# Results of a pair weighed before they are turned, and turned by a transposing DMA instead of TensorE

## The chip, the cores and the metric

The kernel runs on one core of one Trainium2 chip. The metric is the device time of one execution in microseconds. Each of the core's engines (TensorE = PE, VectorE = DVE, ScalarE = ACT, GpSimd = POOL, SyncE = SP) works through its own instructions in order, and they meet only at semaphores. DMAs are issued from SP's queue and, the indirect ones, from POOL's.

## The reference, cut to what matters

```python
# x: (16, 256, 128); E = 8 experts, cap = 2 * 256 / 8 = 64 tokens per expert and row
def ffn(x, gate_w, w1, w2):
    probs = softmax(x @ gate_w)                          # (B, T, E)
    top_p, top_idx = top_k(transpose(probs, (0, 2, 1)), cap)
    xin = take_along_axis(x[:, None], top_idx[..., None], axis=2)
    h = gelu(einsum('BElC,ECH->BElH', xin, w1))          # H = 512
    y = einsum('BElH,EHC->BElC', h, w2) * top_p[..., None]
    return zeros((B, T, C)).at[b_idx, top_idx].add(y)
x = x + 0.5 * ffn(layernorm(x), ...)
x = x + attn(layernorm(x), ...)                          # projection, scan over T, projection, + z * D
x = x + 0.5 * ffn(layernorm(x), ...)
```

## The kernel before, in words

The batch of 16 rows is cut into four groups of four. A *phase* is one FFN on one group: phases 0 to 3 are the first FFN, 4 to 7 the second, with the attention-like part (`att_*`, eight blocks `a` of two rows) between them. A *unit* `n` is one expert of one phase (64 units), a *pair* `yp` two experts (32 pairs, four to a phase). Routing (scores, softmax, eight top-8 rounds `a_round` on DVE) is done for two phases at a time.

For a pair `k`, POOL fetches the chosen tokens by four indirect DMAs from rows in DRAM (`fetch`, L417), SP turns them with a transposing DMA into `xin` (`turn_in`, L292), and PE multiplies by `w1` in two halves per unit (`up(n, j)`, L1531). ACT applies the gelu (L647), PE multiplies by `w2` (`down(n, j)`, L1551) into one PSUM bank, `y_ps`, which all pairs share. There the result stands with channels in the partitions and slots along them:

- ACT copies the bank to `yt` (`y_copy`, L661), which frees it for the next pair.
- PE turns `yt` with four float32 transposes into the bank `turn_ps` (`turn_y`, L1563), so that slots stand in the partitions.
- DVE multiplies each slot by its weight (`y_weigh`, L1139) into `yf`; ACT makes the float16 high half (`y_high_copy`, L668), and DVE (L1146, phases 0 to 3 and the last pair) or POOL (L424) the low half, both in `ys`.
- PE adds the pair's rows to their tokens by products with one-hot matrices (`scatter`, L1573), sixteen per row of the batch, and DVE adds the sum to `x` (`x_update`, L1153).

The order of each engine's work, SP's and POOL's DMAs included, is written out by hand in one list per engine. PE's list has `turn_y` calls strewn among `up` and `down`. All four lists put off the scatter of a phase by one pair or more, but for phase 3 and phase 7.

Of the kernel before, what the change touches and what calls it, by code (L numbers as in the profile page):

```python
# [6 lines left out]
FP32 = mybir.dt.float32  # L7
# [3 lines left out]
ALU = mybir.AluOpType  # L11
# [22 lines left out]
def macaron_kernel(nc, x_d, w_in_d, b_in_d, log_a_d, b_vec_d, c_d, d_d, gate_d, w1_d, w2_d, out_d):  # L34
# [6 lines left out]

    B, T, C = x_d.shape
# [15 lines left out]
    RING = 4  # L58
    assert C == P and SLOTS == 256 and 2 * CAP == P and HC == 4 and NG == 4 and TH == 2 and E == 8
# [9 lines left out]
    ROUTED = [(0, 1), (2, 3), (4, 5), (6, 7)]  # L69

# [35 lines left out]
    with ctx:  # L106
# [11 lines left out]
        w2s = sb("w2s", [P, 2, E, HC, C], FP16)  # L118
# [60 lines left out]
        top_s = sb("top_s", [P, NG, PAIRS, GB])  # L179
# [5 lines left out]
        hs = sb("hs", [P, BUFS, 2, HC * SLOTS], FP16)  # L185
        yt = sb("yt", [P, 2, GB, 2, CAP])
        yf = sb("yf", [P, 2, GB, C])
        ys = sb("ys", [P, 2, GB, PAIRS, C], FP16)


        rows_d = [nc.dram_tensor(f"rows{p}", [GB * T, 2 * C], FP16, kind="Internal").ap() for p in range(NPH)]
# [3 lines left out]
        att_ps, turn_ps, y_ps = ps[:, ATT, :], ps[:, TURN, :], ps[:, Y, :]  # L195
        gate_sum, w_sums = ps[:, 0, 0:1], (ps[:, 1, 0:PAIRS], ps[:, 2, 0:PAIRS])

# [6 lines left out]
        def score_of(q):  # L204

            return ps[:, ATT, (q % 2) * GT * E:(q % 2 + 1) * GT * E]
# [13 lines left out]
        xn_high, xn_high_act, xn_ready_dve = sem("xn_high"), sem("xn_high_act"), sem("xn_ready_dve")  # L220
        rows_out = [sem(f"rows_out{k}") for k in range(NPH)]
# [5 lines left out]
        placed, topk_read, onehot_ready = sem("placed"), sem("topk_read"), sem("onehot_ready")  # L227
# [4 lines left out]
        y_turned, y_weighed, y_high, y_split = sem("y_turned"), sem("y_weighed"), sem("y_high"), sem("y_split")  # L232
        y_split_dve, scattered, x_updated, out_sent = sem("y_split_dve"), sem("scattered"), sem("x_updated"), sem("out_sent")
# [25 lines left out]
        def turned_uses(c):  # L259

            return (c - 4) // 2 + 1
# [7 lines left out]
        def _(sp):  # L269
# [25 lines left out]

            def x_write(g):
# [18 lines left out]
            for c in range(4):  # L315
                rows_write(c)
            turn_in(0)
            xn_turn_dma(4)
            rows_write(4)
            turn_in(1)  # L320
            xn_turn_dma(5)
            rows_write(5)
            turn_in(2)
            rows_write(6)
            xn_turn_dma(6)
            xn_turn_dma(7)
            rows_write(7)
            turn_in(3)
# [1770 lines left out]
```

## Time and profile before

| | us |
|---|---|
| median of 3 runs | 341.95 (341.66 to 344.87) |
| profiled execution | 342.11 |
| its span, first to last instruction | 340.3 |
| mean granted clock of TensorE | 0.995 of full |

The time is that of a whole execution, the span that of its instructions; the profile's numbers all belong to the one execution of 342.11 us.

### The profile page before, as it was taken

Reading aid. Unit: us, or ns where it says so; the run is one execution under the profiler, and the core shown is the slowest. Engines: PE = TensorE matmul, PEld = TensorE weight load, DVE = VectorE, ACT = ScalarE, POOL = GpSimd, SP = SyncE. Lnnn points to the kernel's source line nnn. Section 1 sums busy time; section 2 is a strip of 40 time slices with the busy share of each in tenths; the row PEclk is TensorE's granted clock in tenths of the full one; section 3 lists DMA queues with packets and bytes.
Section 4 is the critical chain, followed back from the end, with each engine's and each line's share of the span. In section 5 each row is a group of like instructions: output and inputs, shape, how many; then the busy total and the mean of one; then the engine's idle time right before and its main releaser. Section 6 shows DMA issues by size and latency. Waiting matters only on the chain.

```text
span 340.3 us, 6493 instructions
## 1 busy us (share of the span) xinstructions
PE 284.3 (84%) x2338; PEld 242.2 (71%) x2338; DVE 228.4 (67%) x819; ACT 159.6 (47%) x201; POOL 179.1 (53%) x181
## 2 busy tenths in 40 slices
PE   0240019988999999999997798999999999999994
PEld 0240007767878879798886577888888888888884
DVE  5959897878767788779399888788498470111213
ACT  1588404546642551555644213454853263365051
POOL 4700288787217877841020078888634787781140
PEclk9999999999999999999999989999999999999999
DMA  6984026973403345445300022588520363741022
GB/s 209 340 217 122 10 69 143 190 154 87 94 7 80 85 99 75 101 97 128 79 2 2 0 71 71 65 200 192 119 34 25 86 147 77 148 101 40 0 64 62
DMA packets 70495, 33.13 MB, mean 97 GB/s; under 512 B 49600, under 2 KB 66368, under 8 KB 70464
## 3 DMA queue, kind: packets, MB, share of 16 engines
q1 hardware_dynamic: 66368, 24.33, 31.5%
q0 software_dynamic: 4096, 8.40, 10.3%
q8 instruction: 18, 0.29, 0.3%
q14 instruction: 13, 0.11, 0.1%
HBM read 14.88 MB, written 6.29 MB: 62 GB/s over the span
## 4 chain that ended last, share of the span: by engine, by line
PE 72%; issue 9%; SPq 7%; POOL 4%; DMA 4%; ACT 2%; DVE 1%; DVEq 0%; POOLq 0%; ACTq 0%
PE ps L1551 30%; PE ps L1531 22%; PE ps L1573 7%; PE ps L1563 4%; SPq L309 4%; POOL fetched L417 3%; PE ps L1621 3%; PE ps L1622 2%; PE ps L1611 2%; DMA fetched<-rows,places 1%; DMA xin<-fetched 1%; ACT yt L661 1%; DMA rows<-xn 1%; SPq L310 1%; PE ps L1603 1%
## 5 line engine op out<-in xcount | busy, mean ns | idle before, releaser
L417 POOL DMA_INDIRECT fetched<-rows,places x128 | 130.8, 1022 | 90.9 <-DVE places L1099 56.6
L1551 PE MATMUL ps<-hf,w2f 128*128 128x256 f32 x512 | 130.5, 383 | 2.5 <-ACT yt L661 1.4
L1531 PE MATMUL ps<-xin,w1s 128*128 128x256 f16 x768 | 103.8, 277 | 11.4 <-DMA xin<-fetched 11.4
L647 ACT ACTIVATE hf<-ps,gelu_scale 128x1024 f32<-128x1024 f32 x64 | 71.1, 1113 | 75.5 <-PE ps L1531 59.9
L1551 PEld LDWEIGHTS ps<-hf,w2f 128*128 128x128 f32 x512 | 88.7, 190 | 13.2 <-ACT hf L647 2.1
L1531 PEld LDWEIGHTS ps<-xin,w1s 128*128 128x128 f16 x768 | 75.1, 99 | 31.9 <-DMA xin<-fetched 12.0
L1139 DVE TENSOR_TENSOR yf<-ps,top_s 128x512 f32<-128x512 f32 x32 | 22.0, 688 | 37.1 <-PE ps L1563 35.0
L661 ACT ACTIVATE yt<-ps,wide_scale 128x512 f32<-128x512 f32 x32 | 21.9, 684 | 32.8 <-PE ps L1551 32.8
L1573 PEld LDWEIGHTS ps<-ys,onehot 128*128 128x128 f16 x512 | 30.9, 98 | 4.6 <-issue 1.8
L1573 PE MATMUL ps<-ys,onehot 128*128 128x128 f16 x512 | 33.4, 219 | 0.6 <-DVE x L1153 0.5
L1109 DVE TENSOR_SCALAR onehot<-iota,idx_s 128x256 f16<-128x256 f16 x128 | 30.2, 317 | 5.0 <-PE ps L1573 4.9
L424 POOL TENSOR_TENSOR ys<-yf,ys 128x512 f16<-128x512 f32 x15 | 17.3, 1159 | 27.1 <-ACT ys L668 27.1
L1153 DVE SCALAR_TENSOR_TENSOR x<-ps,out_scale,x 128x512 f32<-128x512 f32 x16 | 11.9, 747 | 29.2 <-PE ps L1573 29.2
L668 ACT CAST ys<-yf 128x512 f16<-128x512 f32 x32 | 19.3, 617 | 23.1 <-PE ps L1573 14.5
L398 POOL TENSOR_TENSOR rstd<-var_eps,half_neg 128x4 f32<-128x4 f32 x16 | 16.8, 1050 | 11.9 <-DVE var_eps L952 11.5
L956 DVE TENSOR_SCALAR zf<-x,mv,rstd 128x128 f32<-128x128 f32 x64 | 19.6, 373 | 4.4 <-POOL rstd L398 4.1
L1563 PE MATMUL ps<-ident,yt 128*128 128x128 f32 x128 | 19.5, 275 | 2.2 <-ACT yt L661 2.1
L408 POOL TENSOR_TENSOR rstd_a<-var_eps_a,half_neg 128x4 f32<-128x4 f32 x8 | 8.6, 1072 | 19.3 <-DVE var_eps_a L952 19.2
L1563 PEld LDWEIGHTS ps<-ident,yt 128*128 128x128 f32 x128 | 15.0, 141 | 4.6 <-ACT yt L661 3.2
L608 ACT CAST xn<-zf 128x512 f16<-128x512 f32 x14 | 8.5, 618 | 17.0 <-DVE zf L956 16.9
L1621 PE MATMUL ps<-c_mat,hseq 128*128 128x128 f32 x64 | 13.7, 298 | 2.2 <-DVE hseq L1019 2.1
L945 DVE BATCH_NORM_STATS2 stats<-x 128x6 f32<-128x128 f32 x64 | 13.8, 277 | 1.3 <-DMA x<-in_L_attn_x_dram 1.3
(107 smaller groups left out, 281.2 us busy)
## 6 DMA issues: line engine op xcount, KB each, us to landing
rows<-xn SPq DMA_DIRECT2D x16, 256.0 KB, 3.3
w1f<-in_L_ffn_w_dram SPq DMA_DIRECT2D x2, 1024.0 KB, 9.1
fetched<-rows,places POOLq DMA_INDIRECT x128
x<-in_L_attn_x_dram SPq DMA_DIRECT2D x3, 512.0 KB, 8.1
out_dram<-x SPq DMA_DIRECT2D x3, 512.0 KB, 3.2
x<-in_L_attn_x_dram SPq DMA_DIRECT2D x2, 256.0 KB, 3.2
xin<-fetched SPq DMA_TRANSPOSE x32
out_dram<-x SPq DMA_DIRECT2D x2, 256.0 KB, 2.5
```

The costliest lines, as they stand in the source:

```text
L417: nc.gpsimd.indirect_dma_start(out=fetched[:, k % RING, b, :], out_offset=None, in_=rows_d[p], in_offset=bass.IndirectOffsetOnAxis(ap=plac ...
L647: nc.scalar.activation(hf[:, n % BUFS, :], ps[:, lo:lo + 2, :].rearrange("p a s -> p (a s)"), ACT.Gelu, scale=gelu_scale[:, :]).then_inc(g ...
L661: nc.scalar.activation(yt[:, yp % 2, :, :, :], y_ps.rearrange("p (a b s) -> p b a s", a=2, b=GB), ACT.Copy, scale=by).then_inc(y_copied, 1)
L668: nc.scalar.copy(ys[:, 0, :, yp % PAIRS, :], yf[:, yp % 2, :, :]).then_inc(y_high, 1)
L956: last = nc.vector.tensor_scalar(z[:, t, :], x[:, tiles.start + t, :], m[:, t, 0:1], r[:, t:t + 1], ALU.subtract, ALU.mult)
L1109: last = nc.vector.tensor_scalar(onehot[:, p % 3, b, q, :], iota[:, b * T:(b + 1) * T], idx_s[:, p % NG, q, b:b + 1], None, ALU.is_equal)
L1139: nc.vector.tensor_tensor(yf[:, yp % 2, :, :], turn_ps.rearrange("p (b c) -> p b c", b=GB), top_s[:, p % NG, i, :].unsqueeze(2).broadcast_ ...
L1531: last = nc.tensor.matmul(ps[:, 2 * (n % 2) + j, m * SLOTS:(m + 1) * SLOTS], w1s[:, a, e, k4 * P:(k4 + 1) * P], xin[:, n // 2 % RING, :, e ...
L1551: last = nc.tensor.matmul(dst, w2f[:, e, k4, :], hf[:, n % BUFS, slots], start=(k4 == 0), stop=(k4 == HC - 1))
L1563: last = nc.tensor.transpose(turn_ps[:, b * P:(b + 1) * P], yt[:, yp % 2, b, :, :].rearrange("p a s -> p (a s)"), ident[:, :])
L1573: last = nc.tensor.matmul(sum_of(sb_)[:, h * C:(h + 1) * C], onehot[:, p % 3, b, q, h * P:(h + 1) * P], ys[:, part, b, q, :], start=(b % 2 ...
L1621: nc.tensor.matmul(dst, hseq[:, rows], c_mat[:, :], start=True, stop=False)
```

## The change

Pairs 0 to 30 no longer pass through `yt`, TensorE and `turn_ps`. DVE reads the bank `y_ps` itself and multiplies it, channels in the partitions, by a tile that holds the pair's 256 weights in every partition. ACT and DVE or POOL split the product into halves in `yx` (two buffers), and SP turns both halves with one transposing DMA into `ys`. The weights go to DRAM when a routing is done (`weights_write`, four of them) and come back spread over all partitions (`weights_read`, one per pair, ring of four). Pair 31 still goes the old way, by `turn_last`. The unused `w2s` halves and their eight instructions are gone, `scores` uses another PSUM bank, a phase's `ys` has its own layout, and all lists of order are written anew: every engine's list differs.

```diff
+            def weights_write(r):
+                sp.wait_ge(top_found, r + 1)
+                sp.dma_start(weights_d[r], top[0:GB * E * len(ROUTED[r]), :]).then_inc(weights_out, 16)
+
+            def weights_read(k):
+                p, i = divmod(k, PAIRS)
+                r = routing_of(p)
+                lo = ROUTED[r].index(p) * GB * E
+                sp.wait_ge(weights_out, 16 * (r + 1))
+                if k >= W_RING:
+                    sp.wait_ge(y_weighed, k - W_RING + 1)
+                src = weights_d[r][lo:lo + GB * E, :].rearrange("(a b q o) s -> a b q (o s)", a=1, b=GB, q=PAIRS)[:, :, i, :]
+                sp.dma_start(w_all[:, k % W_RING, :, :], src.broadcast_to([P, GB, 2 * CAP])).then_inc(weights_in[k % W_RING], 16)
+
+            def turn_y(yp):
+                wait_results(sp.wait_ge, yp)
+                if yp >= PAIRS:
+                    sp.wait_ge(scattered, (yp // PAIRS) * GB)
+                sp.dma_start_transpose(out=ys[:, yp % PAIRS, :, :, :].rearrange("p a b c -> p (a b) c"),
+                                       in_=yx[:, yp % 2, :, :, :].rearrange("p a b s -> p (a b s)")).then_inc(y_back[yp % 2], 16)
...
             def y_high_copy(yp):
                 act.wait_ge(y_weighed, yp + 1)
-                if yp >= PAIRS:
+                if yp == LAST:
                     act.wait_ge(scattered, (yp // PAIRS) * GB)
-                nc.scalar.copy(ys[:, 0, :, yp % PAIRS, :], yf[:, yp % 2, :, :]).then_inc(y_high, 1)
+                elif yp >= 2:
+                    act.wait_ge(y_back[yp % 2], 16 * (yp // 2))
+                nc.scalar.copy(halves_of(yp)[:, 0, :, :], yf[:, yp % 2, :, :]).then_inc(y_high, 1)
...
             def y_weigh(yp):
-                dve.wait_ge(y_turned, yp + 1)
-                dve.wait_ge(topk_read, phases_placed(p))
+                if yp < LAST:
+                    dve.wait_ge(down_done, 2 * yp + 2)
+                    dve.wait_ge(weights_in[yp % W_RING], 16 * (yp // W_RING + 1))
+                else:
+                    dve.wait_ge(y_turned, 1)
                 if yp >= 2:
                     wait_results(dve.wait_ge, yp - 2)
-                nc.vector.tensor_tensor(yf[:, yp % 2, :, :], turn_ps.rearrange("p (b c) -> p b c", b=GB),
-                                        top_s[:, p % NG, i, :].unsqueeze(2).broadcast_to([P, GB, C]),
-                                        ALU.mult).then_inc(y_weighed, 1)
+                if yp < LAST:
+                    nc.vector.scalar_tensor_tensor(yf[:, yp % 2, :, :].rearrange("p b s -> p (b s)"), y_ps(yp),
+                                                   wide_scale[:, :] if wide(2 * yp) else Y_SCALE,
+                                                   w_all[:, yp % W_RING, :, :].rearrange("p b s -> p (b s)"),
+                                                   ALU.mult, ALU.mult).then_inc(y_weighed, 1)
...
             def down(n, j):
...
-                    if e % 2 == 0:
-                        hold(y_copied, n // 2)
-                dst = y_ps[:, (e % 2) * SLOTS:(e % 2 + 1) * SLOTS]
+                    if e % 2 == 0 and n >= 2:
+                        hold(y_weighed, n // 2)
+                dst = y_ps(n // 2).rearrange("p (b a s) -> p b a s", b=GB, a=2)[:, :, e % 2, :]
...
-            def turn_y(yp):
-                hold(y_copied, yp + 1)
-                turn_bank_free()
+            def turn_last():
+                hold(y_copied, 1)
+                hold(gelu_done, UNITS - 1)
                 for b in range(GB):
-                    last = nc.tensor.transpose(turn_ps[:, b * P:(b + 1) * P], yt[:, yp % 2, b, :, :].rearrange("p a s -> p (a s)"), ident[:, :])
+                    last = nc.tensor.transpose(last_ps[:, b * P:(b + 1) * P], yt[:, b, :], ident[:, :])
                 last.then_inc(y_turned, 1)
-                asked["y"] += 1
...
             def scatter(sb_):
                 p = sb_ // GB
                 hold(onehot_ready, sb_ + 1)
-                wait_results(hold, PAIRS * p + PAIRS - 1)
+                wait_turned(hold, PAIRS * p + PAIRS - 1)
```

The new lists, where the prediction speaks of them, read as follows.

```text
SP, early:     ... xn_turn_dma(5) weights_read(4) turn_in(2) turn_y(0) xn_turn_dma(6) rows_write(6)
               xn_turn_dma(7) rows_write(7) turn_in(3)
SP, at T:      turn_y(14) weights_write(2) turn_y(15) weights_read(16..19) turn_in(16)
               rows_write(12) xn_turn_dma(12) turn_in(17) xn_turn_dma(13) rows_write(13) turn_in(18)
PE, phase 2:   down(23,1) | up(25,0) scores(9) up(25,1) down(24,0) scores(10) up(26,0) down(24,1)
               up(26,1) down(25,0) up(27,0) down(25,1) | scatter(8)
PE, phase 5:   down(47,1) | up(48) up(49) down(48) down(49), both halves each | scatter(20)
PE, at T:      down(31,1) | turn_topk(2) att_turn(5) att_in_proj(5) scatter(12) scatter(13)
               att_out_proj(5) scatter(14) scatter(15) att_turn(6) att_in_proj(6) | up(32,0)
   before:     down(31,1) | turn_y(15) turn_topk(2) att_out_proj(4) scatter(12) scatter(13) att_turn(5)
               scatter(14) att_in_proj(5) scatter(15) att_out_proj(5) | up(32,0)
DVE, at T:     ... a_round(2,6) att_norm(5) y_weigh(15) a_round(2,7) y_low_part(15) topk_double(2)
               att_add(4) topk_spread(4) ...
PE, end:       up(63,0) up(63,1) down(62) down(63) turn_last scatter_first(28..31) scatter_last(28..31)
```

## Rows read from the trace of the kernel before

**Rows 1.** Page: busy time of the engines, share of the span, instructions.

```profile
PE 284.3 (84%) x2338; PEld 242.2 (71%) x2338; DVE 228.4 (67%) x819; ACT 159.6 (47%) x201; POOL 179.1 (53%) x181
```

**Rows 2.** Timeline around the first `turn_in`: its issue, and PE's start on what it brought.

```profile
47.15 1.34 SPq L292 DMA_TRANSPOSE xin<-fetched  x1
...
50.02 4.96 PE L1531 MATMUL ps<-xin,w1s 128*128 128x256 f16 x24 [11.13 <-DMA xin<-fetched]
```

**Rows 3.** PE's waits from 50 us on: line, releaser, us in total, times, longest.

```profile
PE ps L1531 <- DMA xin<-fetched: 11.4, 2, 11.1
...
PE ps L1563 <- ACT yt L661: 2.1, 3, 0.8
...
PE ps L1551 <- ACT yt L661: 1.4, 2, 1.0
```

**Rows 4.** Timeline of the end: the last scatter.

```profile
335.23 1.07 PE L1573 MATMUL ps<-ys,onehot 128*128 128x128 f16 x16 [0.15 <-DVE ys L1146]
```

**Rows 5.** Windows: length, PE, PEld, DVE, ACT, POOL busy, granted clock, DMA share, GB/s.

```profile
58.00:66.00 8.00, 7.50 (x70) 6.38 (x69) 6.64 (x19) 4.46 (x6) 6.67 (x7) 1.00 0.86 198
...
195.00:207.00 12.00, 10.18 (x102) 9.21 (x102) 10.16 (x40) 1.36 (x2) 9.10 (x9) 0.88 0.22 56
...
215.00:225.00 10.00, 10.00 (x76) 8.60 (x74) 8.21 (x26) 5.14 (x8) 8.49 (x9) 1.00 0.94 173
```

**Rows 6.** Groups by line: busy us, mean ns, then idle time before them and releaser.

```profile
L1139 DVE TENSOR_TENSOR yf<-ps,top_s 128x512 f32<-128x512 f32 x32 | 22.0, 688 | 37.1 <-PE ps L1563 35.0 <-issue 1.5 <-DVE ranked L1070 0.2
L661 ACT ACTIVATE yt<-ps,wide_scale 128x512 f32<-128x512 f32 x32 | 21.9, 684 | 32.8 <-PE ps L1551 32.8
...
L1563 PE MATMUL ps<-ident,yt 128*128 128x128 f32 x128 | 19.5, 275 | 2.2 <-ACT yt L661 2.1
...
L668 ACT CAST ys<-yf 128x512 f16<-128x512 f32 x32 | 19.3, 617 | 23.1 <-PE ps L1573 14.5 <-DVE yf L1139 8.4
L424 POOL TENSOR_TENSOR ys<-yf,ys 128x512 f16<-128x512 f32 x15 | 17.3, 1159 | 27.1 <-ACT ys L668 27.1
...
L398 POOL TENSOR_TENSOR rstd<-var_eps,half_neg 128x4 f32<-128x4 f32 x16 | 16.8, 1050 | 11.9 <-DVE var_eps L952 11.5
...
L1153 DVE SCALAR_TENSOR_TENSOR x<-ps,out_scale,x 128x512 f32<-128x512 f32 x16 | 11.9, 747 | 29.2 <-PE ps L1573 29.2
```

**Rows 7.** Timeline of PE in a steady stretch: start, us, instruction, count.

```profile
85.86 0.60 PE L1563 MATMUL ps<-ident,yt 128*128 128x128 f32 x4
86.29 1.04 PE L1551 MATMUL ps<-hf,w2f 128*128 128x256 f32 x4
87.17 0.82 PE L1531 MATMUL ps<-xin,w1s 128*128 128x256 f16 x6
87.83 1.03 PE L1551 MATMUL ps<-hf,w2f 128*128 128x256 f32 x4
```

**Rows 8.** SP's DMA queue, 44 to 50 us (one `turn_in`): packets, MB, share.

```profile
q1 hardware_dynamic: 1056, 0.26, 19.4%
```

**Rows 9.** The same from 24 to 30 us (four `rows_write`).

```profile
q1 hardware_dynamic: 2651, 1.10, 64.3%
```

**Rows 10.** DMA issues of the whole span: count, KB each, us from issue to landing.

```profile
rows<-xn SPq DMA_DIRECT2D x16, 256.0 KB, 3.3
...
d_row<-in_L_attn_D_dram SPq DMA_DIRECT2D x1, 64.0 KB, 3.2
```

**Rows 11.** SP's queue: what it waited for, us in total, times, longest.

```profile
SPq L292 <- DMA fetched<-rows,places: 196.8, 31, 38.8
```

**Rows 12.** Chain that ended last: the transposing DMA of pair 3, issue to landing.

```profile
70.10 4.62 DMA xin<-fetched
```

**Rows 13.** Timeline between phases 3 and 4: after `down(31, 1)`, and `up(32, 0)`.

```profile
191.35 0.69 ACT L661 ACTIVATE yt<-ps,wide_scale 128x512 f32<-128x512 f32 x1 [0.29 <-PE ps L1551]
...
201.76 9.52 SPq L292 DMA_TRANSPOSE xin<-fetched  x2
...
206.94 2.61 PEld L1531 LDWEIGHTS ps<-xin,w1s 128*128 128x128 f16 x24
```

More of the change, by code:

```diff
@@ L259, in turned_uses, with halves_of, wait_turned @@
         def turned_uses(c):
-            return (c - 4) // 2 + 1
+            return (c - PRE) // 2 + 1
+        def halves_of(yp):
+            return yx[:, yp % 2, :, :, :] if yp < LAST else ys[:, yp % PAIRS, :, :, :]
+        def wait_turned(wait, yp):
+            for k in range(2):
+                if yp >= k:
+                    wait(y_back[k], 16 * ((yp - k) // 2 + 1))
         block = ctx.enter_context(nc.Block())
@@ L314, in _ @@
                 sp.dma_start(dst[:, :], src.rearrange("(c a) -> c a", a=1)).then_inc(att_in, 16)
-            for c in range(4):
+            for c in range(PRE):
                 rows_write(c)
+            weights_write(0)
+            weights_read(0)
+            weights_read(1)
+            weights_read(2)
+            weights_read(3)
             turn_in(0)
             xn_turn_dma(4)
+            turn_in(1)
             rows_write(4)
-            turn_in(1)
+            rows_write(5)
             xn_turn_dma(5)
-            rows_write(5)
+            weights_read(4)
             turn_in(2)
+            turn_y(0)
+            xn_turn_dma(6)
             rows_write(6)
-            xn_turn_dma(6)
             xn_turn_dma(7)
@@ L335, in _ @@
             turn_in(10)
+            weights_read(11)
+            turn_y(7)
             turn_in(11)
-            turn_in(12)
-            turn_in(13)
-            turn_in(14)
+            weights_read(12)
             xn_turn_dma(8)
             rows_write(8)
+            xn_turn_dma(9)
+            turn_in(12)
+            rows_write(9)
+            turn_y(8)
+            weights_read(13)
+            turn_in(13)
+            turn_y(9)
+            turn_in(14)
+            weights_read(14)
+            turn_y(10)
@@ L342, in _ @@
             turn_in(15)
-            rows_write(9)
-            xn_turn_dma(9)
+            xn_turn_dma(10)
             rows_write(10)
-            xn_turn_dma(10)
+            weights_read(15)
+            turn_y(11)
+            rows_write(11)
             xn_turn_dma(11)
-            rows_write(11)
+            turn_y(12)
+            turn_y(13)
+            turn_y(14)
+            weights_write(2)
+            turn_y(15)
+            weights_read(16)
+            weights_read(17)
+            weights_read(18)
@@ L349, in _ @@
+            weights_read(19)
             turn_in(16)
-            turn_in(17)
-            turn_in(18)
             rows_write(12)
             xn_turn_dma(12)
+            turn_in(17)
             xn_turn_dma(13)
             rows_write(13)
+            turn_in(18)
+            weights_read(20)
+            turn_y(16)
+            xn_turn_dma(14)
+            rows_write(14)
             turn_in(19)
+            weights_read(21)
+            xn_turn_dma(15)
             turn_in(20)
-            rows_write(14)
```

873 lines of the change are left out of this document (413 added, 460 removed).

## Prediction

> **What bounds the kernel now.** The page comes first: PE is busy for 284.3 of 340.3 us [rows 1], and no other engine is above 67%. PE's share is below 100% mainly because of the start: its first `up` begins at 50.02 us [rows 2], after a wait of 11.1 us, the longest of all [rows 3]. From there to the end of the last scatter (335.23 + 1.07 = 336.3 [rows 4]) is 286 us. The view of PE's waits over that stretch has nine groups; without those 11.1 us they come to 10 us, none over 1.3 in one piece. So after 50 us PE is the bound, and a microsecond of PE work taken out there is worth about one, until something else becomes late.
>
> Two places are not like that. Between phases 3 and 4 PE is busy for 10.18 of 12 us, with the clock at 0.88 of full [rows 5]: PE waits for the results of pair 15 and for the top-k of the second FFN, then for the fetch behind it. And from 58 to 66 us the DMA engines are at 0.86 [rows 5], with PE fed pair by pair as tokens land.
>
> **What is removed, on PE.** `turn_y` is four transposes. Its group has 19.5 us busy for 32 calls, 0.61 each [rows 6], but neighbouring matmuls overlap it. What PE gives to it is the distance from its start to the next one's: 86.29 - 85.86 = 0.43 us [rows 7]. 31 calls go: 31 x 0.43 = 13.3 us. The other end is 31 x 0.61 = 18.9. I take 13.3, since distances between starts add up to the time and busy spans don't.
>
> **What is removed elsewhere.** ACT loses 31 copies of 684 ns, 21 us [rows 6]. It stands at 47% [rows 1], so this is worth only what PE waited for it: 2.1 us before `turn_y` and 1.4 before `down` [rows 3], 3.5 in all. The `w2s` work on ACT and DVE lies in the first 90 us, beside PE's wait for the first fetch or behind PE's own work: nothing.
>
> **The shared bank changes its owner.** `down` of the next pair may start when `y_ps` is read. ACT did that in 684 ns; now DVE does, by a scalar-tensor-tensor from PSUM. The nearest row is `x_update`, 747 ns for the same size, against 688 for the old `y_weigh` [rows 6]: 31 x 0.06, about 2 us of DVE, off the path. What counts is when DVE gets to it. DVE is busy for 8.2 of 10 and 10.2 of 12 us where it is fullest [rows 5] and works in order: a top-8 round, a one-hot build or a wait for a scatter may be ahead. A half `up` takes PE 87.83 - 87.17 = 0.66 us and a half `down` 87.17 - 86.29 = 0.88 [rows 7]; the new list puts two or more halves of `up`, so 1.3 to 2.6 us, between the last `down` of a pair and the first of the next. That covers 0.2 of semaphore (0.15 idle behind its releaser in [rows 4]) and 0.75 of product, and some 0.4 of queue. Cost: from nothing to 31 x 0.4 = 12.4 us, a DVE that comes 0.8 late each time. I take 0.2 at each of the 24 pairs of phases 0 to 5, where DVE has much else: 5 us.
>
> `down` now writes its 256 columns in four pieces of 64. The trace has no such write; the reads of `xin` are in pieces too, at 0.66 us for six matmuls of 256 columns [rows 7], 0.11 each and no slower than the rest, so I take nothing, with 0.1 per unit (6 us over 64) as the far end.
>
> **The new transfers.** One `turn_in` moves 256 KB; in a window of 6 us with it alone the queue's share is 19.4% [rows 8]: 1.16 us of all engines. `turn_y` as a DMA has the same size and shape, so 31 x 1.16 = 36 us. A `weights_read` is 256 KB in 512-byte pieces. Four `rows_write`, of such pieces, and a little more fill 64.3% of 6 us for 1.10 MB [rows 9]: about 0.9 us each, 32 x 0.9 = 29 us. The only spread load, `d_row`, took 3.2 us to land for 64 KB, where 256 KB of rows take 3.3 [rows 10]; if reading one row many times is that slow, it is up to 3 us each. I take 0.9, as `d_row` stood behind other loads. SP issues 67 more DMAs, 31 at 1.3 us [rows 2] and 36 at about half of that, near 60 us. It has sat 197 us waiting for tokens [rows 11], so the time is there, but `turn_in` now stands behind `turn_y` and `weights_read` and what they wait for.
>
> The Trainium skill ("VectorE: DVE Perf Modes", section "The three transpose paths") says to transpose a 128x128 block on TensorE where PSUM will do, and gives the DMA 1309 ns for one against 390 ns on TensorE. By that the eight blocks of a pair would hold the DMA for 10.5 us (an estimate from that page), longer than PE needs for a pair. The trace disagrees: eight blocks took 1.16 us in one DMA [rows 8].
>
> **The turned results come later.** From issue to use, a transposing DMA took 50.02 - 47.15 = 2.9 us on quiet engines [rows 2], 4.6 on loaded ones [rows 12]. The path from the end of `down` to a usable `ys` was copy 0.68, turn 0.66, weigh 0.69, high 0.62, low 0.69 or 1.16 [rows 6], with gaps about 4.2. It becomes 0.2 + 0.75 + 0.15 + 0.62 + 0.1 + 0.69 (POOL 1.16) + 0.1 + 2.9 = 5.5 to 6.0, and 7.7 loaded. The `scatter` of the phase waits for it. In phase 2 five half `up`, four half `down` and two `scores` of about 0.3 stand in between, 7.4 us; in phase 5 four and four, 6.2; phases 1, 4 and 6 have 7.5 to 7.8 in the same way, phase 0 far more. So it is hidden when quiet and sticks out by 1 to 2 us when loaded. I take 0.5 us at each of four phases: 2 us, with 0 and 10 as ends.
>
> **Between phases 3 and 4.** Call T the end of `down(31, 1)`, 191.3. `up(32, 0)` came at 206.94, T + 15.6, and its `turn_in` was issued at 201.76, T + 10.5 [rows 13]. After: `att_add(4)` now comes ahead of `topk_spread(4)`, 0.7 later; one `ffn_rstd` of 1.05 us [rows 6] and its gap stand among the four fetches, 1.2 later. So `turn_in(16)` is issued at T + 12.4, and with 2.9 more `up(32)` starts at T + 15.3. PE's work in that stretch is some 9 us both times: the chain binds it, it keeps its length, and `turn_y(15)` saves nothing there. Then `turn_in(17)` is behind `rows_write(12)` and `xn_turn_dma(12)`, which need DVE's norm after the scatters, about T + 18 by the sum of DVE's list, and lands at T + 22 or later, while `up(34)` could start at T + 22. I take 2 us lost, 0 to 4.
>
> **The end.** Pair 30 must be turned by DMA: 6.0 us after `down(61, 1)`, while `up(63)` and four halves of `down` give 1.3 + 3.5 = 4.8. The first scatters start 1.2 us after the last `down` instead of at once. Pair 31's own chain is as before, and the scatters that must precede its last products end 0.4 behind it: 0.5 us, 0 to 2.
>
> **Early.** From 58 to 75 us two loads of weights and `turn_y(0)` join full DMA engines, and the two `turn_y` saved on PE don't count where landing tokens set the pace. Some slack in POOL's new order speaks the other way. Nothing beyond the sum, -1 to 3.
>
> **Sum.** 340.3 - 13.3 - 3.5 + 5 + 2 + 2 + 0.5 = 333.0 us of span. The profiled execution (342.11) has 1.8 us around its span and stands 0.2 above the median: 334.6, say 334.5 us.
>
> **Rivals.** *DVE hands the bank over late* (no change): waits for scatters and top-8 rounds lie ahead of `y_weigh`, and the cost is 12.4 instead of 5. Then 342. For it: DVE at 82% in places, and one bank only. Against: PE's 1.3 to 2.6 us of cover, and an almost idle DVE in phases 6 and 7. *Transfers come late* (slower): SP's queue is in order, and a `turn_y` that waits for its low half holds a `turn_in`. Turned results that need 10 us instead of 6 make phases 1, 2, 4, 5 and 6 wait 3 us each, 15; `xin` comes late by 3 from 58 to 75 and by 2 from 215 on, where DMA is already at 0.94 [rows 5]. That is 20 in place of the 2 above: 352.5. It decides where the path from `down` to `ys` exceeds about 8 us. The skill's rule above would give this in a stronger form. For it: the full DMA stretches. Against: a pair asks 1.16 + 1.16 + 0.9 and about 1 for its fetch, 4.2 us of DMA, and PE takes 4 x 0.66 + 4 x 0.88 and 0.9 of scatter, 7. *All is hidden*: only the tail and the stretch at T remain, 327.
>
> **How the numbers follow.** Forecast with its bounds (330 to 338.5) 0.49, all hidden 0.13, late bank 0.22, late transfers 0.16. A measurement of this kernel can tell about 1%, 3.4 us, from no change. Faster by over 1% (below 338.5): 0.62. Within 1%: 0.22. Slower: 0.16. The range is 326 to 345, which leaves out most of the slower rival and a sliver below.
>
> **What would show it.** Of the 128 transposes of `yt` four are left, and PE's busy time is 266 to 271. PE's waits from 50 us on list `yf` before `down` (4 to 5 us in all; 10 or more is the bank rival) and the DMA of `ys` before the scatters (2 to 3 us; 12 or more is the transfer rival). The distance from `down(31, 1)` to `up(32, 0)` stays within 1 us of 15.6. The queue's DMA time grows by 60 to 70 us. The new `y_weigh` takes about 750 ns. The prediction is wrong if `weights_read` holds the engines for several us, or if DVE's list runs late against PE's from phase to phase.

## The result: no gain, where 2% was forecast

| | before | after |
|---|---|---|
| median | 341.66 us (20 runs) | 343.56 us (20 runs, 341.11 to 347.13) |
| ratio to before, 95% interval | 1 | 1.0041 [1.0021, 1.0061] |
| profiled execution / its span | 342.11 / 340.3 | 343.36 / 341.3 |
| mean granted clock over the runs | 0.993 to 0.995 (the four batches of the experiments) | 0.979 |

Ratios and intervals, here and below, leave out executions that took over 1.5% more than the fastest of their kernel (2 of these 20); the medians hold all.

The forecast was 334.5 us, with 326 to 345 as range and 0.62 on faster. It is 9 us off, and the case "within 1%" had 0.22. That 343.56 lies inside the range is luck: the upper part of the range stood for a bank handed over late, which cost 0.8 us (below).

The page of the kernel after, its lines that answer to [rows 1] and [rows 10], with the clock by fortieths of the span and SP's DMA queue (before: 66368 packets, 24.33 MB, 31.5%):

```profile
PE 275.4 (81%) x2214; PEld 230.1 (67%) x2214; DVE 221.8 (65%) x801; ACT 136.4 (40%) x166; POOL 177.5 (52%) x181
...
PEclk9999999999999999999999696999999999999999
...
q1 hardware_dynamic: 115792, 40.65, 60.1%
...
w_all<-weights SPq DMA_DIRECT2D x31, 256.0 KB, 4.2
rows<-xn SPq DMA_DIRECT2D x16, 256.0 KB, 3.5
...
xin<-fetched SPq DMA_TRANSPOSE x32, 4.5
```

PE is less busy by 9 us and the span is not shorter. PE's waits after, from 50 us on (against [rows 3]):

```profile
PE ps L1586 <- DMA xin<-fetched: 18.4, 6, 13.9
PE ps L1552 <- DMA xt<-xn: 4.3, 4, 1.5
PE ps L1568 <- DVE top L1149: 3.1, 1, 3.1
PE ps L1658 <- DVE za L1023: 2.1, 1, 2.1
PE ps L1666 <- ACT zt L734: 1.4, 2, 0.7
PE ps L1606 <- DVE yf L1195: 0.8, 3, 0.3
PE ps L1619 <- ACT yt L765: 0.8, 1, 0.8
```

The reader is to see what is there and what isn't. The bank's new owner costs 0.8 us (`yf` before `down`), and no wait for the turned results (`ys` before a scatter) is listed at all: in this execution the two steps of the path that the change rebuilds are hidden. Runs 3 and 4 show that the second has little to spare. What has grown is the wait for *inputs*: `xin` from 11.4 to 18.4, and new waits for `xt` (the transposed normalised tokens), for the top-k and for `za`.

Windows of before and then of after: length, PE, PEld, DVE, ACT, POOL busy, granted clock, DMA share, GB/s.

```profile
50.00:80.00 30.00, 26.60 (x203) 21.42 (x204) 23.04 (x80) 16.12 (x20) 24.25 (x23) 1.00 0.71 148
80.00:185.00 105.00, 103.92 (x860) 89.01 (x859) 81.03 (x294) 51.49 (x64) 49.67 (x49) 1.00 0.33 74
185.00:215.00 30.00, 24.97 (x185) 20.73 (x184) 25.07 (x93) 8.73 (x13) 15.64 (x16) 0.94 0.17 43
215.00:275.00 60.00, 59.57 (x487) 51.10 (x485) 45.09 (x164) 31.22 (x38) 40.49 (x40) 1.00 0.54 113
```

```profile
50.00:80.00 30.00, 23.69 (x182) 19.06 (x183) 18.50 (x74) 12.79 (x15) 23.59 (x24) 1.00 1.02 183
80.00:185.00 105.00, 104.27 (x851) 88.73 (x849) 84.18 (x297) 47.32 (x56) 48.15 (x48) 1.00 0.72 131
185.00:215.00 30.00, 23.23 (x155) 17.71 (x154) 23.95 (x94) 6.69 (x9) 17.45 (x17) 0.77 0.52 115
215.00:275.00 60.00, 55.30 (x435) 45.83 (x434) 43.89 (x156) 25.05 (x29) 38.83 (x39) 1.00 0.82 160
```

From 50 to 80 us the DMA share is now at its top. From 80 to 185 PE stays full with the DMA engines twice as busy as before: the traffic cost nothing there. From 185 to 215 the clock is at 0.77 of full, from 215 to 275 PE has 4.7 us of holes where it had 0.4.

**A ledger of PE.** Of both traces: the stretch of each row, PE's idle time in it, what the 1.2 GHz level added (half of PE's busy time at that level), and the rest, PE's work at full clock. T is the end of `down(31, 1)`.

| stretch | before: length, idle, low clock, work | after |
|---|---|---|
| start to `up(0)` | 50.0, 41.8, 0, 8.2 | 52.9, 44.7, 0, 8.2 |
| `up(0)` to `up(8)` | 30.6, 3.4, 0, 27.2 | 30.3, 3.4, 0, 26.9 |
| `up(8)` to T | 110.7, 1.9, 0, 108.8 | 104.7, 0.7, 0, 104.0 |
| T to `up(32)` | 15.7, 4.3, 1.6, 9.9 | 19.5, 6.8, 4.0, 8.8 |
| `up(32)` to `up(36)` | 15.5, 0, 0, 15.5 | 17.0, 0, 1.8, 15.2 |
| `up(36)` to `up(48)` | 49.1, 0.4, 0, 48.7 | 49.9, 4.7, 0, 45.2 |
| `up(48)` to the end of PE | 64.6, 0.3, 0, 64.4 | 62.9, 1.6, 0, 61.4 |
| sum | 336.3, 52.1, 1.6, 282.7 | 337.3, 61.9, 5.8, 269.7 |

PE's work fell by 13.0 us, where the sum had 13.3. Idle time grew by 9.8 and the low clock by 4.2, and the three give +1.0.

The stretch between phases 3 and 4, timeline of after (start, length, engine and instruction, count, idle before it and releaser):

```profile
188.36 0.74 DVE L1195 SCALAR_TENSOR_TENSOR yf<-ps,wide_scale,w_all 128x512 f32<-128x512 f32 x1
...
190.71 1.26 SPq L339 DMA_TRANSPOSE ys<-yx  x1
190.79 0.21 DVE L1149 COPY top<-top 64x128 f32<-64x128 f32 x1
...
191.06 0.36 PE L1568 MATMUL ps<-ident,top 64*128 64x64 f32 x1 [3.13 <-DVE top L1149]
...
192.06 2.20 SPq L332 DMA_DIRECT2D w_all<-weights  x4
...
200.07 1.23 SPq L315 DMA_TRANSPOSE xin<-fetched  x1
...
204.01 0.93 PE L1658 MATMUL ps<-ident,za 128*128 128x128 f32 x4 [2.07 <-DVE za L1023]
...
205.61 2.08 PE L1666 MATMUL ps<-zt,w_in 128*128 128x512 f32 x2 [0.68 <-ACT zt L734]
...
207.47 0.85 PE L1586 MATMUL ps<-xin,w1s 128*128 128x256 f16 x3
```

The turn for `up(32)` was issued at 200.07 and, with the 2.9 us of [rows 2], there by about 203 (an estimate), yet `up(32)` starts at 207.47, since `att_turn(6)` and `att_in_proj(6)` now stand ahead of it in PE's list and wait for DVE and ACT (2.07 and 0.68 us). Two matmuls of L1666 take 2.08 us here at 1.2 GHz, and took 1.02 at 178.84 at 2.4 GHz.

### The profile page after: what moved, and what is told of

The parts are those of the page before. It is cut to its first block, busy times and chain, and to the rows that moved or that the text cites. A ratio compares the mean times of both kernels' runs of the same rounds, so it can differ in the third digit from the quotient of the medians.

```text
span 341.3 us, 6286 instructions
## 1 busy us (share of the span) xinstructions
PE 275.4 (81%) x2214; PEld 230.1 (67%) x2214; DVE 221.8 (65%) x801; ACT 136.4 (40%) x166; POOL 177.5 (52%) x181
## 4 chain that ended last, share of the span: by engine, by line
PE 37%; issue 24%; POOL 15%; DMA 10%; SPq 9%; DVE 4%; POOLq 0%; ACT 0%; DVEq 0%
PE ps L1606 16%; PE ps L1586 12%; POOL fetched L529 11%; PE ps L1628 5%; DMA xt<-xn 4%; SPq L355 4%; DMA xin<-fetched 3%; POOL yx L536 2%; DMA fetched<-rows,places 1%; SPq L339 1%; PE ps L1666 1%; POOL rstd L510 1%; PE ps L1677 1%; PE ps L1676 1%; DMA rows<-xn 1%
## 5 line engine op out<-in xcount | busy, mean ns | idle before, releaser
L529 POOL DMA_INDIRECT fetched<-rows,places x128 | 128.1, 1001 | 89.8 <-DVE places L1169 56.0
L1606 PE MATMUL ps<-hf,w2f 128*128 128x256 f32 x512 | 129.2, 383 | 0.8 <-DVE yf L1195 0.8
L1586 PE MATMUL ps<-xin,w1s 128*128 128x256 f16 x768 | 104.5, 280 | 18.4 <-DMA xin<-fetched 18.4
L1195 DVE SCALAR_TENSOR_TENSOR yf<-ps,wide_scale,w_all 128x512 f32<-128x512 f32 x31 | 23.3, 750 | 59.9 <-PE ps L1606 59.1
L773 ACT CAST yx<-yf 128x512 f16<-128x512 f32 x31 | 19.0, 614 | 32.2 <-DVE yf L1195 32.2
L536 POOL TENSOR_TENSOR yx<-yf,yx 128x512 f16<-128x512 f32 x15 | 17.4, 1162 | 25.0 <-ACT yx L773 25.0
L510 POOL TENSOR_TENSOR rstd<-var_eps,half_neg 128x4 f32<-128x4 f32 x16 | 17.9, 1122 | 15.1 <-DVE var_eps L1019 14.8
L520 POOL TENSOR_TENSOR rstd_a<-var_eps_a,half_neg 128x4 f32<-128x4 f32 x8 | 8.3, 1040 | 20.0 <-DVE var_eps_a L1019 19.8
L1537 PE MATMUL ps<-ident,xn 128*128 128x128 f16 x32 | 4.1, 309 | 11.9 <-POOL xn L516 11.2
L734 ACT COPY zt<-ps 128x512 f32<-128x512 f32 x8 | 4.7, 584 | 22.7 <-PE ps L1658 22.7
L1137 DVE FIND_INDEX8 idx<-top,ranked 64x8 uint32<-64x256 f32 x32 | 13.1, 410 | 0.0
L1086 DVE TENSOR_TENSOR_SCAN hseq<-decay,bt 128x256 f32<-128x256 f32 x16 | 10.2, 678 | 3.9 <-ACT bt L741 3.1
```

The lines of the kernel that those rows point to most:

```text
L510: nc.gpsimd.tensor_tensor(rstd[:, c % 2, :], var_eps[:, c % 2, :], half_neg[:, :], ALU.pow).then_inc(ln_rstd, 1)
L529: nc.gpsimd.indirect_dma_start(out=fetched[:, k % RING, b, :], out_offset=None, in_=rows_d[p], in_offset=bass.IndirectOffsetOnAxis(ap=plac ...
L536: nc.gpsimd.tensor_tensor(lo, yf[:, yp % 2, :, :], hi, ALU.subtract).then_inc(y_split, 1)
L773: nc.scalar.copy(halves_of(yp)[:, 0, :, :], yf[:, yp % 2, :, :]).then_inc(y_high, 1)
L1195: nc.vector.scalar_tensor_tensor(yf[:, yp % 2, :, :].rearrange("p b s -> p (b s)"), y_ps(yp), wide_scale[:, :] if wide(2 * yp) else Y_SCAL ...
L1586: last = nc.tensor.matmul(ps[:, 2 * (n % 2) + j, m * SLOTS:(m + 1) * SLOTS], w1s[:, a, e, k4 * P:(k4 + 1) * P], xin[:, n // 2 % RING, :, e ...
```

## The experiments

All are compared with runs of the kernel before on the same chip, 341.2 to 341.9 us in the four batches (341.66 in that of the result), so a difference between runs of two batches can be off by some 0.5 us. The profiled execution of a run is one of its executions, and not always a typical one. Theories: A, the transfers; S, SP's in-order queue; B, the chain and the clock between phases 3 and 4; C, PE's time isn't worth its price.

**1. The transfers taken out of the kernel after.** Loads only for the first four pairs (other weights for the rest); no turns (the results are scattered unturned); both.

```diff
+                if k >= W_RING:                   # in weights_read: the first four sets serve all pairs
+                    return
```
```diff
+                return                            # in turn_y: ACT, DVE and POOL write their halves to ys
```

> The changed kernel, but weights are read from DRAM for pairs 0 to 3 only; all later pairs are multiplied by those (so the output's weights are left wrong), and 27 of the 31 loads of 256 KB are gone, with their issues and waits in SP's queue. Theory A (what PE saved comes back as waits for tokens, because the one in-order queue of SP and the DMA engines behind it carry the new transfers): PE's waits for xin fall from 18 us in all, 14 of them before the first up, by 3 us or more, and the time falls by 5 to 7 us, to about 337. Theory B (the loss is the chain between phases 3 and 4 and the low clock that its idle PE brings, and the transfers are hidden): within 2 us of the changed kernel's 343.6. Theory C (the 0.43 us per turn was no time of PE's to begin with): within 2 us as well.

> The changed kernel without its 31 transposing DMAs of results: the halves are written where the turned ones would land (two phases of buffers in place of one, so that nothing new waits), and PE scatters them unturned, so the sums are not the reference's. Weight loads are kept. Theory A: 31 transfers and their waits leave SP's queue, turn_in is issued earlier, 7 to 10 us less, 334 to 337. Theory B: within 2 us of 343.6, except for 1 to 2 us at the scatters after phase 3. Theory C: as B.

> Both edits together: results not turned, and the weights of pairs 0 to 3 used throughout. This is the changed kernel's order with none of its new traffic. Theory A: the forecast's sum without waits, 327 to 331. Theory B: 341 or more. Theory C: 339 or more.

340.93 us (ratio to before 0.9967 [0.9933, 1.0002]), 341.99 (1.0 [0.9968, 1.0032]) and 339.47 (0.9944 [0.9914, 0.9973]). Against the 343.56 of the kernel after: 2.6, 1.6 and 4.1 us. By the ratios, each to its own batch, it is 2.5, 1.4 and 3.3 us. So the transfers cost something, and without any but the first four loads the kernel is still 5 us above the forecast of 334.5, and 8 above the 331 at the end of theory A's range.

**2. TensorE's time alone taken out of the kernel before:** one of the four transposes of each pair is done, three quarters of a pair's results are stale.

```diff
-                for b in range(GB):
+                for b in range(GB if yp in (0, NPH * PAIRS - 1) else 1):
```

> The kernel before with its turn_y cut to one transpose of four for pairs 1 to 30 (three quarters of the results are left stale, so those values are wrong); order, waits and all other engines as before. 90 transposes of 0.108 us go from PE. Theories A and B: PE's time is worth its full price after 50 us, 9.7 us less, 331 to 334, less what is lost between phases 3 and 4. Theory C: it gives back little, 338 or more.

337.83 us, 0.989 [0.9848, 0.9932]. 90 transposes fewer, which by the 0.43 us for four are 9.7 us, gave 3.8 by the ratio (3.6 in the medians, four executions). Its PE ledger says where the rest is: work -8.6 us, idle +3.7. No DMA, no order and no queue differs from before, so a microsecond of PE was worth 0.4 in this kernel already.

**3. The orders, one by one, in the kernel after.** SP: `turn_in(0)`, `turn_in(16)` and `turn_in(24)` ahead of loads of weights. DVE: the last top-8 round and the top-k ahead of `y_weigh(15)`. PE and ACT: `att_turn(6)` and `att_in_proj(6)` behind the first `up` of phase 4, `att_out_proj(4)` behind the last `down`. Then all three with POOL's start (`fetch(0, 3)` ahead of `ffn_rstd(4)`) as before.

```diff
-            att_turn(6)
-            att_in_proj(6)
             up(32, 0)
             up(32, 1)
+            att_turn(6)
             up(33, 0)
+            att_in_proj(6)
             up(33, 1)
```

> The changed kernel with three places of SP's list turned round: turn_in(0) and turn_in(16) stand ahead of the second to fourth load of weights, and turn_in(24) ahead of weights_read(26), which waits for DVE's product of pair 23. Traffic and all other lists stay. If the loss in the second half is SP's order (theory S): PE's wait of 2.4 us at up(48, 0) goes, the first up comes 1 us sooner, 2 to 3.5 us less in all. If it is the load on the DMA engines (theory A), turn_in waits there instead: within 1 us of the changed kernel, 343.6.

> The changed kernel with DVE's list turned round at T, the end of down(31, 1): the last top-8 round and topk_double(2) come ahead of att_norm(5) and of the product of pair 15, and topk_spread(4) ahead of att_add(4). Theory B (the loss between phases 3 and 4 is the top-k behind the product of pair 15, and the low clock after PE's idle time): PE's wait of 3.1 us for the top-k falls to 1 or less, T to up(32, 0) from 19.5 to 17.5 us or less, time 2 to 4 us less. Theory A: within 1 us.

> The changed kernel with PE's list as before at T: att_out_proj(4) after down(31, 1) instead of ahead of down(30), and att_turn(6), att_in_proj(6) among up(32) and up(33) instead of ahead of them, with ACT's zt_copy(6) and bt_make(6) moved behind the first gelu. No traffic changes. Theory B: PE's waits there (3.1, 2.1, 0.7, 0.7 us) are filled with work it has anyway, less of the stretch runs at half clock, T to up(32, 0) 16 to 17.5 us with 0.4 us more work in it, time 2 to 5 us less. Theory A: within 1 us.

> These three edits together, and POOL's fetch(0, 3) and fetch(1, 0) ahead of ffn_rstd(4) as before. All new transfers are kept. If the method is sound and only the lists are wrong: first up at 50.5 to 51.5, T to up(32, 0) near 16, no wait at up(48, 0), 334 to 337 us, which is faster than the kernel before by over 1%. If the load on the DMA engines is what costs: 340 or more.

342.4 (1.0029 [1.0008, 1.005]), 343.6 (1.0052 [1.0024, 1.0079]), 340.71 (0.9971 [0.9943, 1.0]) and 341.79 (1.0002 [0.9972, 1.0032]). Each did its local job. SP's order cut the wait of `up(48)` from 2.43 to 0.63 us, and 1.6 us of new waits came in the next two: 0.55 of `scatter(20)` for the turned results and 1.07 for `xin`. The top-k order took out most of PE's 3.1 us wait for it, and a 3.2 us wait for `x` took its place. PE's order brought T to `up(32)` from 19.5 to 15.9 and the clock of the runs from 0.979 to 0.991, and laid bare a wait of 1.79 us for the bank: `att_out_proj(4)` had covered it where the change put it, between `down(29)` and `down(30)`. Only PE's order clearly pays, 2.9 us in the median and 2.4 by the ratios. SP's gives 1.2, with intervals that overlap, the top-k none, and all three together (with POOL's) are no better than PE's alone. In the trace of all together the turned results come late too:

```profile
PE ps L1628 <- DMA ys<-yx: 1.4, 1, 1.4
```

**4. Who issues the loads, and two attempts at the best version.** ACT instead of SP issues `weights_read`; that with PE's and POOL's order; PE's and POOL's order with `turn_in(24)` ahead of its load.

```diff
-                sp.dma_start(w_all[:, k % W_RING, :, :], ...)
+                act.dma_start(w_all[:, k % W_RING, :, :], ...)
```

> The changed kernel (343.6 us) with its 31 loads of 256 KB of weights issued by ScalarE instead of SyncE; the same bytes move and every wait stays, only no transfer on SyncE's queue stands behind a load that waits for a buffer. Theory S (SyncE's order of issue delays turn_in and turn_y): SyncE's idle time on y_weighed (25.8 us) is gone, the wait of up(48,0) falls from 2.4 us to under 1, and the median falls by 1.5 to 3 us, to 340.5 to 342. Theory A (the bytes themselves): 343 to 344, the transposes take as long as now. Theory B (the chain and the clock between phases 3 and 4): 343 to 344, first chunk after that stretch at about 207.5 us as now.

> The changed kernel with the loads issued by ScalarE, att_turn(6) and att_in_proj(6) behind the first chunks of phase 4, and GpSimd's first steps in the order of the kernel before. Each piece ought to give back what it was seen to cost: 2.9 us of the order of att_turn(6) (340.7 us measured with that alone), 2 to 3 us of the later first chunk, and by theory S 1.5 us more. If the costs are separate (S and B both) it runs in 337 to 339. If the idle time only moves to the next late input, as with three orders put back at once (341.8 us), it runs in 340 to 342.

> The changed kernel with att_turn(6) and att_in_proj(6) behind the first chunks of phase 4 (340.7 us with that alone), GpSimd's first steps in the order of the kernel before, and turn_in(24) ahead of the load of weights 26; the loads stay on SyncE. If the costs add up: 337.5 to 339.5. If idle time only moves to the next late input: 340 to 341.5. Beside the kernel with the loads on ScalarE it tells what the queue of issue is worth: theory S has this one 1 us slower or more, theory A within 0.7 us.

344.93 (1.0082 [1.005, 1.0114]), 346.59 (1.0159 [1.0114, 1.0204]) and 341.96 us (0.9993 [0.9963, 1.0023]). SP's queue with the loads gone from it:

```profile
SPq L315 <- DMA fetched<-rows,places: 54.0, 16, 10.4
SPq L328 <- DVE yx L1206: 38.0, 11, 6.9
SPq L328 <- POOL yx L494: 23.5, 9, 4.8
```

Its waits for `y_weigh` are gone (25.8 us in the kernel after), its waits for tokens and results grew by 41, and PE's wait for `xin` is 19.8 instead of 18.4. Theory S falls for the loads: `up(48)` waits 1.1 us, as it said, and nothing is gained. Moving them to ACT costs 1.4 us alone and 4.6 with the other orders (346.59 against 341.96, where `turn_in(24)` differs as well). The trace of the first shows little of it, as it is of the fastest of its eleven executions (341.70). A part is seen at T, in the timelines of the second (346.59) and then of the third (341.96):

```profile
200.52 3.85 ACTq L742 DMA_DIRECT2D w_all<-weights  x4
201.25 2.61 SPq L315 DMA_TRANSPOSE xin<-fetched  x1
...
208.38 2.74 PE L1586 MATMUL ps<-xin,w1s 128*128 128x256 f16 x12 [6.14 <-DMA xin<-fetched]
```
```profile
190.39 2.22 SPq L332 DMA_DIRECT2D w_all<-weights  x4
...
198.40 1.59 SPq L315 DMA_TRANSPOSE xin<-fetched  x1
...
202.08 1.48 PE L1586 MATMUL ps<-xin,w1s 128*128 128x256 f16 x12 [3.51 <-DMA xin<-fetched]
```

In ACT's list the four loads come up just as the turn for `up(32)` is issued, and it took 7.1 us from issue to use, where 3.7 were enough with the loads 8 us ahead of it. The rest of the cost stays open: ACT's list is in order too and its issues may hold up copies, but no run separates this.

**5. The transfers put into the kernel before.** Behind each of the first 31 `turn_in` a load of 256 KB and a transposing DMA of the same size as `turn_y`, which nothing uses (for room, `hs` lies in the memory of the unused `w2s`). The turns have the packets of the real ones, 256 B. The loads don't: their 256 KB came in packets of 2048 B at 111 ns, those of `weights_read` in packets of 512 B at 31 ns, so this traffic is like the change's and not the same.

```diff
             turn_in(k)
+            extra_load(k)      # 256 KB, one row of w2 to all partitions
+            extra_turn(k)      # dma_start_transpose, 128 x 1024 float16
```

> The kernel before (341.4 us), its TensorE work and its order untouched, with a transposing DMA of 128 x 1024 fp16 and a broadcast load of 256 KB added behind each of the first 31 turn_in, whose results nothing uses. It leaves out nothing. Theory A: the traffic costs the kernel before what taking it out gave back after the change, 4 us or more: 345 to 348. Theory S or B: the transfers fill time between SyncE's waits, and it runs in 341.5 to 343, with TensorE's waits for the turned tokens grown by under 2 us.

> The run of 353.8 us with its 31 loads of 256 KB alone, no added transpose. Shares by the queue's time: the loads are 8 MB in 512 B packets, about 17000 of them at 30 ns, 32 us of the 98 us that the changed kernel's queue time grew; so a third of the 12.4 us, 345 to 346. If the loads are what delays the fetched tokens: 350 or more.

> The run of 353.8 us with its 31 transposes alone, no added load. By the queue's time the transposes are two thirds, 349 to 350, and the two runs' excesses add up to 12.4 us. If TensorE's waits come from the issue (each transpose holds SyncE's queue 1.2 us) it is the same 349 to 350, but with the waits for the normalised tokens growing rather than the waits for fetched ones; under 344 it is the loads.

353.76 us (1.0365 [1.0324, 1.0407]), with loads alone 345.8 (1.0119 [1.0073, 1.0166]), with turns alone 345.67 (1.011 [1.0077, 1.0143]). The one run with both, its queue and PE's waits from 50 us on:

```profile
q1 hardware_dynamic: 103568, 40.59, 57.1%
```

```profile
PE ps L1611 <- DMA xin<-fetched: 13.8, 3, 11.2
PE ps L1577 <- DMA xt<-xn: 6.8, 5, 2.0
```

That execution, of 352.16 us, is the fastest of its six, with a span 9.7 us above before's. Its PE ledger: work 284.3 (+1.6), idle 60.0 (+7.9), low clock 1.7 (+0.1). So the excess is nearly all waits. They lie mainly at the inputs of phases: 3.5 us more between `up(0)` and `up(8)`, 4.0 between `up(36)` and `up(48)`, a wait of 1.77 for `xt` at 165.8. Loads and turns cost about the same, 3.9 and 3.7 us (intervals of 1.6 and 1.1 us to either side), although they took 28 and 46 us of queue time: the share of queue time doesn't rank them. And the two together (12.4) cost more than their sum (7.6). Their queue time isn't a sum either, 93 us instead of 75, as the packets of 256 B took 25.8 ns with both and 22.3 with turns alone. That what one kind of transfer takes of the slack, the other doesn't find, is one reading of this, and not shown.

**6. The same transfers as late as in the kernel after:** a turn waits for its pair's results, a load for the pair four earlier, in SP's in-order queue.

> The kernel before with the same 31 transposes and 31 loads as the run that took 353.8 us, but each of them as late as in the changed kernel: a transpose waits for the results of its pair, a load for the pair four earlier, and they stand behind the turns and writes of the normalised tokens in SyncE's queue. Traffic account: the bytes cost the same wherever they stand, 350 to 354. If the 12.4 us came from standing ahead of the tokens' transfers: 343 to 346. Below 342.5 the traffic is free at these places.

The median is 383.68 us (378.5 to 385.5); the ratio is 1.1125 [1.1074, 1.1176], 38 us, which no theory had. PE's waits from 50 us on and what SP waited for, in an execution of 384.96:

```profile
PE ps L1614 <- DMA xin<-fetched: 40.2, 9, 11.1
```

```profile
SPq L314 <- DVE yf L1222: 45.8, 9, 12.0
SPq L251 <- POOL ys L507: 31.8, 8, 9.5
SPq L251 <- DVE ys L1229: 20.8, 6, 6.3
```

The lists of DVE, ACT and POOL of before finish a pair's results late, since only the scatter needs them, and `turn_in` stood behind them for up to 12 us. The run doesn't weigh the traffic. It shows the price of traffic and waits together in SP's list where the other lists aren't written for it, 38 us or more, against 12.4 where nothing in SP's list waits for a result. The kernel after has such waits in SP's list too, with the other lists written for them, and is 1.9 us above before.

**7. The orders of 3 put back and none of the added transfers.** The kernel of 341.79 us in 3 without loads and turns, as in 1. What is left of the change is PE's saving, ACT's 31 copies gone, the bank's new owner and what the new lists have beside those orders.

> The changed kernel with the three orders of before put back (341.8 us measured) and both added kinds of transfer left out: the results are scattered without being turned, and four sets of weights serve for all pairs. Traffic account: the loss was the orders and the transfers and nothing else, so it runs in 329 to 333. Account of a second bound: 337 to 339, no better than without the transfers in the changed kernel's own order (339.5), and TensorE's waits for turned tokens stay near 18 us from 50 us on.

335.79 us, 0.9814 [0.9784, 0.9845], between the two accounts. PE's waits from 50 us on, in the slowest of the six executions (337.41):

```profile
PE ps L1585 <- DMA xin<-fetched: 14.1, 4, 11.4
PE ps L1551 <- DMA xt<-xn: 5.2, 3, 2.5
PE ps L1605 <- DVE yf L1194: 2.6, 4, 1.8
PE ps L1657 <- DVE x L1091: 2.4, 1, 2.4
```

Its ledger: work 269.0 (-13.7), idle 57.7 (+5.6), low clock 4.7 (+3.1), end 331.3 (-5.0). By stretch against before: `up(8)` to T -7.0, `up(36)` to the end -3.9, `up(0)` to `up(8)` +1.9, and T to `up(36)` +4.0 though it holds but 0.9 us more of work. PE's saving arrives where PE was full for a hundred microseconds, and not where inputs set the pace.

## Why the prediction was wrong, point by point

The runs divide the difference in three, each from its own comparison with before: the change without its transfers and without the orders of 3, -1.9% (-6.2 us, run 7), the transfers on top of it +1.9% (+6.0, to 341.8), those orders +0.4% (+1.8, to 343.6). It is one way to divide it, and the parts don't simply add: without the transfers the same orders cost 1.3% (335.79 against the 339.47 of run 1), and in the change's own orders the transfers cost 3.3 to 4.1 us (run 1) and not 6.0.

- **What bounds the kernel.** The step that failed: "a microsecond of PE work taken out there is worth about one, until something else becomes late". It was worth 0.4 in run 2, which touches nothing else (3.8 us for 8.6 of work), and less than half without the added transfers in run 7 (6.2 for 13.7, though the copies' waits were gone too). The work itself was right (13.0). The clause "until something else becomes late" was priced for the bank and for the scatters, and never for PE's inputs. The rows for it stood there: of the 10 us of waits behind the first `up` 3 lie between 59 and 80 us and 6 between 181 and 206, with 0.86 of DMA from 58 to 66 and PE at 10.18 of 12 between phases 3 and 4 [rows 5]. At such places PE's idle time is small because PE is *just* slow enough. Taking work out makes it wait instead (+3.7 us of idle time in run 2), so short waits now are no proof of slack. Of the steps that run 7 holds the sum had 13.3 + 3.5 - 5 = 11.8 us, and 6.2 came: 5.6 us of the 9 missing. (The sum's 2 us between phases 3 and 4 are counted with the orders here; counted with run 7, which has that loss too, they leave 3.6.)
- **The new transfers.** Forecast 60 to 70 us of queue time; it was 98 (28.6% of the span more; the loads are 31 and not 32). The packets of 256 B took 26 ns on average instead of 22, those of 512 B 31 instead of 29, and a load of 256 KB is about 1 us as estimated. "The time is there", with SP idle for 197 us [rows 11], is the second step that failed. SP's time was there, but the transfers cost 6.0 us with the orders of 3 put back (3.3 to 4.1 in the kernel after), where the sum had 2: 4 us more of the 9. They cost it mostly before PE's inputs: `xin` waits of 18.4 us against 13.9 in run 1 without them, and `xt` and `xin` in run 5. With the orders put back the scatters have their part as well, 1.4 us of waits for `ys` against none in run 7, and 1.9 in the last run of 4. So the rival "transfers come late" named half of the mechanism (from 58 to 75 and from 215 on `xin` comes late) and put most of its price in the wrong place (15 us at the scatters; measured none in the kernel after and at most 1.9 elsewhere).
- **The early stretch.** "Nothing beyond the sum" failed. `up(0)` starts 2.9 us later. 1.3 of it is the issue of the turn (48.46 instead of 47.15), which waits for a fetch behind an `ffn_rstd` in POOL's list; SP had issued its four loads 7 us before. The rest is the turn's own way, 4.5 us from issue to use instead of 2.9, and it varies: 3.4 and 3.6 in two runs of 3 with the same start. In run 7, with POOL's start as before and the turn ahead of three of the loads, it is at 50.0 again. Between `up(0)` and `up(8)` the transposes saved bring nothing, as the prediction said in passing and didn't subtract.
- **Between phases 3 and 4.** Forecast 15.6 within 1 us, measured 19.5, and 2 more at the low clock afterwards. The sum followed DVE, POOL and SP to the `turn_in` (12.4 forecast, 12.1 measured) and stopped there. It didn't walk PE's own list, in which `att_turn(6)` and `att_in_proj(6)` now stand ahead of `up(32)`. Moving them back, with `att_out_proj(4)` and ACT's part, gave 2.9 us (run 3).
- **The clock.** Not priced at all. The 1.2 GHz level took 5.8 us of PE in the trace of after, 1.6 before. It is also why PE is busy for 275.4 us and not for the 266 to 271 that the prediction named: at full clock the work is 269.7.
- **Bank and turned results.** 5 us forecast, 0.8 measured (2.6 with PE's order put back), and 2 forecast, none measured (up to 1.9 in runs 3 and 4): right in mechanism, and too dear for this kernel. `y_weigh` takes 750 ns as forecast. The waits on `yt` went as forecast (0.8 is left at the end).
- **The inputs of phases 4 and 5** weren't in the sum: 4.3 us of new idle time. The largest piece is at `up(48)`, in the timeline of after:

```profile
268.14 0.36 SPq L332 DMA_DIRECT2D w_all<-weights  x1
...
268.88 1.23 SPq L315 DMA_TRANSPOSE xin<-fetched  x1
...
274.33 1.92 PE L1586 MATMUL ps<-xin,w1s 128*128 128x256 f16 x16 [2.43 <-DMA xin<-fetched]
```

The `turn_in` stood behind a load that waited for `y_weigh(22)`, and then took 5.45 us from issue to use, against the 2.9 of [rows 2].

The Trainium skill ("VectorE: DVE Perf Modes", section "Rules for kernel authors") has a 128x128 block turned on TensorE where the result may go to PSUM, and by DMA otherwise. The outcome here agrees with it, but hardly by the time of the turn itself: in the kernel after no scatter waited for a turned result, 1.9 us was the most in any run, and what the turns cost came mostly by what they did to other transfers.

How much is the clock's own, and how much the inputs'? In run 7's trace 3.1 and 5.6 us of the 8.7 that are lacking, but that is its slowest execution. Its fastest had a granted clock of 0.998 and took 333.93 us, 6.3 less than the 340.23 of the kernel before at 1.0 in the same batch. So at nearly full clock PE's 13.7 us are still worth 6.3: the waits alone take half of them. The last run of 4 shows the same from the other side. Its profiled execution (340.14 us) has no low clock before its end, PE's work is 11.0 us below before, its idle time 10.2 above, and the span is 338.0:

```profile
core 0: 338.0 us, clock 0.998
```

What stays open: how much the low clock adds in the median (run 7's slowest execution, 337.41 us, had 0.983); and why the waits that an order of 3 removed came back elsewhere. The traces name what was waited for (the bank, the turned results, `x`), but no run takes these away one by one. No version beats both kernels clearly: PE's order put back (340.71 us) is 0.8% faster than after and 0.3% faster than before, with an interval that ends at 1.0. Its three executions at a clock of 0.999 to 1.0 took 338.2 to 339.3 us, those of before at 1.0 in the same batch 340.8 in the median.

## What to carry to other kernels

PE at 84% with short waits isn't PE with slack behind it. Before a cut of x us on the busiest engine is booked, walk the places where its inputs arrive (phase starts, the joints between stages), and book there only what the feeding chain leaves; here 7 us came through in one long full stretch and little of the rest at the joints. A move to an idle engine's queue is paid by what that queue feeds: price the added transfers at the next input that is due, not by the queue's mean load, and walk every engine's list to the first instruction behind a joint.

## What the runs showed of the hardware

- The granted clock fell to 1.2 GHz where PE had waited at a joint: in the kernel after from 190.6 us, in a wait of 3.13 us, and from 204.3, behind one of 2.07, for 6.8 us each; in the kernel before once, from 194.4 for 3.4 us, behind waits of 0.78 and 0.87 and in another of 0.78. Over the runs the mean was 0.995 before, 0.979 after and 0.991 with PE's order put back. An idle time of PE can thus be paid more than once: T to `up(36)` had 2.5 us more idle time and 4.2 more of low clock. It isn't always: in the last run of 4 PE waited for 3.51 us before `up(32)`, and the clock stayed at full.
- The granted clock differs between executions of one kernel, and the time with it: PE's order put back took 338.2 to 339.3 us at 0.999 to 1.0 and 342.8 to 346.3 at 0.982 to 0.985.
- Two kinds of transfer that cost 3.9 and 3.7 us alone cost 12.4 together, and packets of 256 B took 22.3 ns with one of them and 25.8 with both.
- From 80 to 185 us the DMA share rose from 0.33 to 0.72 and PE stayed at 99%: doubled traffic cost nothing there. From pair 9 to 15 the turn of a pair was issued 10 to 23 us before its first `up`; at `up(48)`, which waited, it was 5.4.
- A transposing DMA of 128 x 1024 float16 held SP's queue mostly for 1.2 to 1.3 us at its issue, and for up to 3.0 in the trace of after; a load of 256 KB mostly for 0.36 to 0.58, once for 0.90.
